# Dealing part of the cache gathers between later patches, with a search per block

**Profile.** How to read it: one execution, slowest core, us unless ns; L and a number is a source line. 1 busy time by engine, 2 the same in 40 slices (tenths; PEclk the granted TensorE clock), 3 DMA queues, 4 the chain that set the end, 5 groups by cost and what they waited for, 6 DMA issues and landing times.

```text
span 138.9 us, 2827 instructions
## 1 busy us (share of the span) xinstructions
PE 118.3 (85%) x874; PEld 85.6 (62%) x874; DVE 101.7 (73%) x246; ACT 91.3 (66%) x317; POOL 87.0 (63%) x88
## 2 busy tenths in 40 slices
PE   0059999999989999942879979999999999999972
PEld 0055234557579888821756658678776767877641
DVE  0689999906999899971388569977899676773842
ACT  3000957665476769871768886987869798787720
POOL 5599368877787778777787777878778770000000
PEclk9999999999999999996589999999999999999999
DMA  4995252233333387931020211121110211010102
GB/s 131 428 371 146 38 151 76 76 110 111 97 106 98 92 189 197 367 119 43 22 70 15 58 33 29 24 71 48 46 42 5 85 28 43 5 38 0 44 1 76
DMA packets 9214, 12.92 MB, mean 93 GB/s; under 512 B 4605, under 2 KB 6801, under 8 KB 9008
## 3 DMA queue, kind: packets, MB, share of 16 engines
q0 software_dynamic: 3552, 6.12, 15.7%
q1 hardware_dynamic: 5088, 3.97, 9.6%
q10 hardware_dynamic: 560, 2.65, 5.7%
HBM read 13.96 MB, written 2.36 MB: 118 GB/s over the span
## 4 chain that ended last, share of the span: by engine, by line
PE 33%; POOL 31%; issue 17%; DVE 8%; ACT 4%; DMA 4%; POOLq 0%; ACTq 0%; DVEq 0%
POOL hist L361 23%; PE bank L949 8%; PE bank L1005 4%; PE bank L988 4%; PE bank L931 4%; PE bank L947 4%; POOL hist L373 3%; PE bank L973 3%; DMA ints_sb<-ints 2%; PE bank L965 2%; DMA hist<-new_rows,patch_idx 2%; PE bank L927 2%; ACT qbd L486 2%; ACT PTbd L500 1%; POOL w_sb L345 1%
## 5 line engine op out<-in xcount | busy, mean ns | idle before, releaser
L361 POOL DMA_INDIRECT hist<-cache,hist_idx x32 | 33.6, 1049 | 12.4 <-issue 9.4
L373 POOL DMA_INDIRECT hist<-new_rows,patch_idx x32 | 33.2, 1037 | 9.7 <-issue 9.7
L474 ACT ACTIVATE shared<-bank,negmax 128x160 f32<-128x160 f32 x64 | 24.6, 389 | 10.0 <-DVE negmax L724 9.1
L724 DVE TENSOR_REDUCE negmax<-bank 128x2 f32<-128x320 f32 x32 | 15.7, 490 | 14.0 <-PE bank L949 13.6
L949 PE MATMUL bank<-shared,qbd 128*128 128x160 f32 x128 | 23.7, 310 | 0.0
L949 PEld LDWEIGHTS bank<-shared,qbd 128*128 128x128 f32 x128 | 20.3, 200 | 0.1
L464 ACT COPY shared<-bank 128x384 f32<-128x384 f32 (+2 forms) x36 | 15.8, 441 | 4.0 <-PE bank L927 3.5
L474 ACT ACTIVATION_READ_ACCUMULATOR shared<-bank,negmax 128x1 f32 x64 | 12.6, 196 | 0.0
L931 PE MATMUL bank<-cst,shared 128*128 128x128 f32 x64 | 12.3, 273 | 0.0
L927 PE MATMUL bank<-cst,hist 128*128 128x128 f32 x32 | 9.5, 298 | 2.8 <-DMA hist<-new_rows,patch_idx 2.8
L947 PE MATMUL bank<-maskr,sel_sb 128*128 128x320 bf16 x32 | 10.1, 315 | 1.8 <-ACT qbd L486 1.5
(11 more groups left out here) (137 smaller groups left out, 255.1 us busy)
## 6 DMA issues: line engine op xcount, KB each, us to landing
xT_sb<-xT ACTq DMA_DIRECT2D x1, 1024.0 KB, 7.7
new_rows<-qkv SPq DMA_DIRECT2D x4, 256.0 KB, 4.8
out<-res SPq DMA_DIRECT2D x8, 128.0 KB, 1.7
low_sb<-low SPq DMA_DIRECT2D x1, 640.0 KB, 7.3
cst<-const ACTq DMA_DIRECT2D x1, 533.5 KB, 4.0
Wqkv_sb<-WqkvT ACTq DMA_DIRECT2D x1, 512.0 KB, 10.7
hist<-cache,hist_idx POOLq DMA_INDIRECT x32, 2.8
sel_sb<-select ACTq DMA_DIRECT2D x1, 512.0 KB, 6.0
```

Of the source, the lines that this page charges most:

```text
L361: nc.gpsimd.indirect_dma_start(hist[:, b, :], None, cache, bass.IndirectOffsetOnAxis(ap=hist_idx[:, b:b + 1].bitcast(U32), axis=0)).then_i ...
L373: nc.gpsimd.indirect_dma_start(hist[:, b, :], None, new_rows, bass.IndirectOffsetOnAxis(ap=patch_idx[:, b:b + 1].bitcast(U32), axis=0), bo ...
L474: nc.scalar.activation(Pr[:, n % 8, h, :], S_ps[n % 2][:, h, :], ACT.Exp, bias=negmax[:, n % 4, h:h + 1], accum_out=esum[:, g % 2, HH * j ...
L724: nc.vector.tensor_reduce(negmax[:, n % 4, :], S_ps[n % 2], AX_X, ALU.max, negate=True).then_inc(v_max, 1)
```

**Timings so far.**

- median of 3 runs: 141.83 us (140.63 to 142.01)
- profiled execution: 140.67 us, its span 138.9 us
- TensorE busy (matmul): 118.3 us, 85%
- VectorE busy: 101.7 us, 73%
- ScalarE busy: 91.3 us, 66%
- GpSimd busy: 87.0 us, 63%
- chain that ended last: TensorE 33%, GpSimd 31%, issue 17%, VectorE 8%
- gathers on that chain: 23% of the span

**Task.**

```python
# x: 32 batches x 32 tokens x 256; each x = x + f(x)
x = x + low_rank(x, W_base, Wt, A, B_w, Wp, scaling, adapter_idx)   # base product + adapter per batch
x = x + einsum('bct,bcd->bdt', x, w1[subjects])                     # 32 x 32 table per batch
x = x + einsum('bct,bcd->bdt', x, w2[conditions])                   # the same with another table
q, k, v = x @ Wq.T, x @ Wk.T, x @ Wv.T; q, k = rope(rms(q)), rope(rms(k))   # 8 heads, 4 groups of 32
k_blocks = k_blocks.at[blk, :, off, :].set(k)                       # new rows into blocks of 16 rows
v_blocks = v_blocks.at[blk, :, off, :].set(v)
k_all, v_all = k_blocks[block_tables], v_blocks[block_tables]       # 257 blocks per batch
p = softmax(where(pos - 128 < kpos <= pos, q @ k_all.T * SCALE, -inf))
x = x + (p @ v_all) @ Wo.T
```

**Modification.** Of the 32 gathers, 20 are issued ahead of the first patch; two more follow each of the first six tiles of patches. The search goes by block rather than by row: cached block numbers of a lane are compared with those of all batches (`near`), and the order of rows is kept within a block. A block gather of each batch's last block, stored behind the table of new rows, serves the rows of the first block that nobody wrote. ScalarE's 40 distance instructions are gone. The angles and the rotation tables are made by GpSimd instead of VectorE. z is computed in two halves of the array's columns, the low-rank products in two halves of its rows, and the tables M as 32 x 32 products rather than padded 128 x 128. The warm-up products stand at the start, on ones. The mask is made on the core instead of loaded, the low-rank weights come in two loads, and the k and q normalisation is multiplied in after the rotation.

```diff
-FIRST, EACH = 16, 3
+EARLY, LATE = 20, 2
@@ sync
-            sp.dma_start(low_sb[:], low).then_inc(s_low, 16)
+            sp.dma_start(low_sb[:, 0:LOW_A], low[:, 0:LOW_A]).then_inc(s_lowA, 16)
             sp.dma_start(Wb_sb[:], WbT.rearrange("p (c n) -> p c n", c=C)).then_inc(s_wb, 16)
+            sp.dma_start(low_sb[:, LOW_A:], low[:, LOW_A:]).then_inc(s_lowB, 16)
...
+            sp.wait_ge(s_blk, 16)
+            sp.dma_start(new_rows[TOK:TOK + EXTRA].rearrange("(b r) n -> b (r n)", r=BLOCK), last_blocks[:]).then_inc(s_ext, 16)
@@ gpsimd
+            link(nc.gpsimd.tensor_scalar(turns[:], turns[:], MAGIC, MAGIC, ALU.add, ALU.subtract))
+            for part in TWO_PI:
+                link(nc.gpsimd.tensor_scalar(cycles[:], turns[:], -part, None, ALU.mult))
+                link(nc.gpsimd.tensor_tensor(ang[:], ang[:], cycles[:], ALU.add))
+            link(nc.gpsimd.tensor_scalar(ang[:, :, 0, :], ang[:, :, 0, :], float(np.pi / 2), None, ALU.add))
+            nc.gpsimd.tensor_scalar(ang[:], ang[:], PI_SAFE, -PI_SAFE, ALU.min, ALU.max).then_inc(g_ang, 1)
...
+            pool.wait_ge(v_idx, 1)
+            gather_blocks(2, last_blocks[:], slice(0, B))
...
-            pool.wait_ge(v_idx, 1)
-            for b in range(B):
+            pool.wait_ge(v_scale, 1)
+            pool.wait_ge(a_sin, 1)
+            for w in range(2):
+                for table, scale, fn in ((rot_same, plus1, 0), (rot_cross, cross1, 1)):
+                    nc.gpsimd.tensor_tensor(free(table[:, 0, w, :], (2 * HD, TILES), (HALF, 2), (1, HALF)),
+                                            free(cossin[:, 0, fn, :], (2 * HALF, TILES), (0, 2), (1, HALF)),
+                                            free(scale[:, w, :], (0, TILES), (HALF, 2), (1, HALF)), ALU.mult).then_inc(g_rot, 1)
+            for b in range(EARLY):
                 gather(b)
             pool.wait_ge(v_patch, 1)
+            nc.gpsimd.memset(PTbd, 0.0).then_inc(z_PTbd, 1)
+            pool.wait_ge(s_ext, 16)
             pool.wait_ge(s_new, 16 * (TILES // 2))
             for i in range(TILES):
                 patch(i)
+                for b in range(EARLY + LATE * i, min(EARLY + LATE * (i + 1), B)):
+                    gather(b)
@@ scalar
-            distances(range(FIRST))
-            for i in range(TILES):
-                act.wait_ge(p_x1, i + 1)
-                nc.scalar.copy(x1[:, i, :], x1_ps[i % 3]).then_inc(a_x1, 1)
-                distances(range(FIRST + EACH * i, min(FIRST + EACH * (i + 1), NCOL)))
+            for k in range(PAIRS):
+                for half in range(2):
+                    act.wait_ge(p_x1, 2 * k + half + 1)
+                    nc.scalar.copy(x1[:, k + PAIRS * half, :], x1_ps[2 * (k % 2) + half]).then_inc(a_x1, 1)
+                if k == 1:
+                    act.wait_ge(g_ang, 1)
+                    nc.scalar.activation(cossin[:], ang[:], ACT.Sin).then_inc(a_sin, 1)
+                    nc.scalar.activation(unread[:], eps[:], ACT.Sqrt)
+                if k == 2:
+                    act.wait_ge(p_M, 1)
+                    act.wait_ge(z_M, 1)
+                    for j in range(BT):
+                        rows = slice(T * j, T * j + T)
+                        nc.scalar.copy(M_sb[rows, :, T * j:T * j + T], M_ps[rows, :, :]).then_inc(a_M, 1)
@@ vector (the search, cut)
+            for m in range(3):
+                last = nc.vector.scalar_tensor_tensor(out=near[:, m, :], in0=all_ps, scalar=looked[:, m:m + 1], in1=order[:],
+                                                      op0=ALU.is_equal, op1=ALU.mult)
...
+            link(nc.vector.tensor_tensor(rows_best[:], free(from_row[:], (0, 3), (B, BLOCK), (1, B)),
+                                         free(step01[:], (B, 3), (0, BLOCK), (1, B)), ALU.mult))
+            link(nc.vector.tensor_tensor(rows_best[:], rows_best[:], free(near[:, 0, 2 * B:], (RUNS * B, 3), (0, BLOCK), (1, B)),
+                                         ALU.add))
+            dve.wait_ge(p_z, 1)
+            nc.vector.tensor_tensor(zm[:].rearrange("p (b t) -> p b t", t=T), z_ps[:, :].rearrange("p (b t) -> p b t", t=T),
+                                    free(mask0[:], (1, B // 2), (0, T)), ALU.mult).then_inc(v_zm, 1)
...
@@ tensor
+            pe.wait_ge(z_ones, 1)
+            for _ in range(5):
+                nc.tensor.matmul(bank[7][:, :], ones[:], free(ones[:], (0, 4), (1, P)), start=True, stop=True)
...
+            for c in range(C):
+                for h in range(2):
+                    last = nc.tensor.matmul(z_ps[ER * h:ER * h + ER, :], AW_sb[:, c, :], xT_sb[:, c, 512 * h:512 * h + 512],
                                             start=(c == 0), stop=(c == C - 1))
-            for _ in range(5):
-                nc.tensor.matmul(bank[1][:, :], cv("ident"), xT_sb[:, 0, 0:512], start=True, stop=True)
```

More of the change, by code:

```diff
@@ L66 @@
 PI_SAFE = 3.1415925
-FIRST, EACH = 16, 3
+PAIRS = TILES // 2
+EXTRA = B * BLOCK
+TABLE = TOK + EXTRA
+EARLY, LATE = 20, 2
 CONST = {}
 _at = 0
-for _name, _n in (("ident", P), ("slot", SLOTS), ("look", LOOK), ("target", 3), ("offset", NCOL),
-                  ("t", 1), ("inv", HALF), ("same", P), ("pick", 4 * TILES), ("adapter", 1),
-                  ("order", RUNS * B), ("key", WINDOW), ("group", P), ("t_eye", T),
+for _name, _n in (("ident", P), ("slot", SLOTS), ("target", 3), ("t", 1), ("inv", HALF), ("same", P),
+                  ("pick", 4 * TILES), ("adapter", 1), ("order", RUNS * B), ("in_block", 2 * BLOCK),
+                  ("extra", 1), ("fall", 2 * BLOCK), ("group", P), ("t_eye", T),
                   ("q_scale", HD), ("k_scale", HD), ("scaling", 1)):
@@ L99, in constants @@
     put("slot", np.arange(SLOTS)[None])
-    put("look", np.arange(LOOK)[None])
-    put("target", (p // B)[:, None] + 4 * np.arange(3)[None] - BACK)
-    put("offset", np.concatenate([np.repeat(p[:, None], B, 1), np.repeat(WINDOW + p[:, None] % T, TILES, 1)], 1))
+    q = p[:, None] // B
+    put("target", np.concatenate([2 * q - BACK, 2 * q + 1 - BACK, q], 1))
     put("t", (p % T)[:, None])
@@ L107, in constants @@
     put("pick", (p[:, None] // B == rb[None] // TILES) & ((p[:, None] % B) // BT == rb[None] % TILES))
-    put("adapter", (p // R)[:, None])
+    put("adapter", (p % ER // R)[:, None])
     i, b = np.arange(RUNS * B) // B, np.arange(RUNS * B) % B
-    put("order", (T * b + BLOCK * i)[None] + BIAS - 0.5)
-    put("key", np.arange(WINDOW)[None])
+    put("order", (T * b + BLOCK * i)[None] + BIAS)
+    put("in_block", np.arange(2 * BLOCK)[None] % BLOCK - BIAS)
+    first = NONE + 0.0 * p[:, None]
+    put("extra", (TOK + BLOCK * (p % B))[:, None] - first)
+    put("fall", first + 2 * BLOCK * q + BLOCK * (np.arange(2 * BLOCK)[None] // BLOCK) + BIAS)
     put("group", p[:, None] // HD == p[None] // HD)
@@ L134, in dram, with cond_resid_kernel @@
     return bass.AP(tensor=ap.tensor, offset=ap.offset, ap=[list(d) for d in dims])
-def cond_resid_kernel(nc, ints, const, low, xT, WbT, W1T, W2, WqkvT, WoT, cache, band, select,
+def cond_resid_kernel(nc, ints, const, low, xT, WbT, W1T, W2, WqkvT, WoT, cache,
                       new_rows, w1_rows, w2_rows, out):
@@ L151, in cond_resid_kernel @@
         low_sb = sb("low_sb", [P, LOW_W])
-        lens_dyn = sb("lens_dyn", [64, 1])
-        xT_sb = sb("xT_sb", [P, C, TOK])
+        early = sb("early", [P, 8 * (HH * KEYS + STEP_W + T)])
+        xT_sb = early[:, 0:C * TOK].rearrange("p (c n) -> p c n", c=C)
+        w1_sb, w2_sb = (early[0:B, at:at + T * T] for at in (C * TOK, C * TOK + T * T))
+        w1_at = C * TOK + 2 * T * T
+        w1_own, w2_own = (early[:, at:at + TILES * T].rearrange("p (i c) -> p i c", c=T) for at in (w1_at, w1_at + TILES * T))
         Wb_sb = sb("Wb_sb", [P, C, D])
@@ L156, in cond_resid_kernel @@
         Wo_sb = sb("Wo_sb", [P, HH, D])
-        maskr = sb("maskr", [P, KEYS], BF16)
-        sel_sb = sb("sel_sb", [P, B, P], BF16)
+        sel_sb = sb("sel_sb", [P, BT, P], BF16)
+        bad = sb("bad", [P, TILES, KEYS], BF16)
+        spare = sb("spare", [P, TILES * WINDOW])
+        ahead = spare[:].bitcast(I32).rearrange("p (i k) -> p i k", i=TILES)
+        last_bad = sb("last_bad", [P, TILES])
+        shifted = sb("shifted", [P, TILES])
         slot0 = sb("slot0", [P, 1], I32)
@@ L169, in cond_resid_kernel @@
         inblk = sb("inblk", [P, NCOL], I32)
[L170 to L184, removed]
+        inblk_rb = sb("inblk_rb", [P, 1], I32)
+        inblk_f = sb("inblk_f", [P, 1])
+        place = sb("place", [P, TILES], I32)
+        slot_of = sb("slot_of", [P, TILES], I32)
+        off_of = sb("off_of", [P, TILES], I32)
+        hit = sb("hit", [P, RUNS, TILES])
+        block_of = sb("block_of", [P, TILES])
+        order = sb("order", [P, RUNS * B])
+        from_row = sb("from_row", [P, BLOCK, B])
+        near = sb("near", [P, 3, RUNS * B])
+        step01 = sb("step01", [P, 3, B])
+        search = sb("search", [P, 3 * BLOCK * B + TILES * RUNS * B])
```

(154 more changed lines are left out.)

286 lines of the change are left out of this document (113 added, 173 removed).

**After the run.** The edit cost 2.8% of the run time.

The changed kernel takes 145.29 us (median of 4 runs, 144.81 to 145.88), the kernel before 141.28 us (median of 4, 140.63 to 142.01). The ratio is 1.0285, 95% interval 1.0207 to 1.0363: slower by about 4 us. The profiled execution has a span of 143.0 us, against 138.9 us before.

What follows compares the result with a forecast made beforehand. GpSimd was taken to bound the front, TensorE the back; with dealt gathers GpSimd's tiles outlast the loop's. Seventh tile 7.7 us late less 5.6 us slack lifts the span from 138.9 to 141 us, time 143.0 us, range 138.5 to 147.5.

Steps and rivals of the forecast that it cites:

- GpSimd bounds the front, TensorE the back: Kernel before: GpSimd's gathers set the first patch, nothing earlier in the prologue helps; then TensorE's loop, 8.05 us a tile.
- Gathers wait for the tables: Prologue: gathers stand behind GpSimd's rotation tables, sine and fourth x1 copy (21 us), so the first comes at 25 us.
- The dealt tile costs GpSimd 9.2 us, more than the loop's 8.05: First six tiles: patches of 6.6 us plus two gathers of 1.3 us make 9.2 us a tile on GpSimd.
- Seventh tile 7.7 us late, 5.6 us of slack: Seventh tile's patches start at 109 instead of 101.52 us; slack takes 5.6 us, about 2 us show at the end.
- The way to the other side: Prologue: x1 and the sine some 5 us earlier, gathers starting near 20 us, time 138.5 us; faster had chance 0.30.
- the expected gain: Front: 12 fewer gathers ahead and new-row stores done near 50 us put the first patch at 54 us, 7 us earlier.

**Why the prediction was right.**

**The main cause.** The changed kernel is slower because GpSimd, which issues every indirect DMA one behind the other, begins its gathers 10.2 us later: at 28.19 us instead of 17.98 us. The gathers now stand behind angles and rotation tables that GpSimd computes itself, and the tables wait for a sine that waits for the prologue. GpSimd has no gap after that, and between its first gather and the seventh tile's first patch lies the same work in both kernels, 83.5 and 83.4 us. So that patch is issued 10.0 us later. In the kernel before it was issued 101.52 us into the span and wasn't needed at once; 5.9 of the 10.0 us were swallowed by that slack, and the span grew by 4.1 us, from 138.9 to 143.0 us. With only the tables put back on VectorE the gathers began at 21.80 us and the kernel took 139.22 us, 6.1 us less than the changed one. So 6.4 of the 10.2 us are shown by a run to be the tables and their wait. The other 3.8 us stand in the trace as the angles and one block gather ahead of the gathers on GpSimd; no run took those away. The indices of the gathers were ready at 8.45 us, against 17.70 us before, so in the changed kernel only what GpSimd had to do and wait for first held them back.

**How large a loss was forecast.** The prediction put the time at 143.0 us, 1.2 us above the 141.83 us of the kernel before, in a range from 138.5 to 147.5 us that holds gains as well as losses. The loss measured was 4.0 us. The path was right, and slower was the likeliest outcome it named, but only at 0.45; the loss it named was about a third of the one that came.

**GpSimd bounds the front, TensorE the back: right.** In the kernel before, the first patch followed the last gather. TensorE's loop took 8.05 us a tile against 6.7 us for GpSimd's patches, though over the first three tiles TensorE still waited for patches. That nothing earlier in the prologue could help holds for the stores of new rows; the gathers themselves had waited 2.99 us for their indices.

**Gathers wait for the tables: right, under-sized.** The fourth copy of x1 was put at 21 us and ended at 22.5 us. The sine and the four products on GpSimd were left 2.7 us (25 less 21 and 1.28 for the table load) and took 4.4 us (23.78 to 28.19), 3.7 of them the products, one of which took 1.44 us. The first gather was put at 25 us and came at 28.19 us. The fourth copy was 1.5 us late; TensorE had stood 2.15 us for a product (zm) that VectorE made only behind two large products of its search. The twenty gathers and the clearing were given 29 us and took 28.4 us (56.54 - 28.19), so the first patch came at 56.54 us, not 54.

**The dealt tile costs GpSimd 9.2 us, more than the loop's 8.05: right.** It measured 9.17 us ((111.55 - 56.54) / 6). With the dealt gathers left out, a tile took 6.7 us, the loop was TensorE's again, and the span fell to 134.7 us.

**Seventh tile 7.7 us late, 5.6 us of slack: right in kind.** It came 10.0 us late, since the first patch was 2.5 us later than forecast, and the slack was 5.9 us (10.0 less the 4.1 us by which the span grew). The 2.5 us less 0.3 us more of slack make up the difference between the 143.0 us forecast and the 145.29 us measured.

**The way to the other side was priced right.** Had the gathers begun near 20 us, the time was to be 138.5 us; with the tables back on VectorE they began at 21.80 us, and it was 139.22 us.

**An earlier first patch is worth nothing by itself.** It came 4.8 us earlier than before, and the end 4.1 us later. With 26 gathers ahead of it instead of 20 it came 7.7 us later and the kernel took 146.83 us, 1.5 us more; with all 32 ahead, 15.1 us later, 151.40 us in one run. In both, the seventh tile's first patch moved by less than 0.7 us. With 32 ahead, what ended last was the loop, 77.7 us behind the first patch, as long as in the kernel before (77.6 us). Without dealing, the whole late start showed at the end (151.40 us against 141.28 us of the kernel before, 10.1 us); dealing brought 6.1 us of it back (145.29 us).

**Where the expected gain went.** The lighter search and the shorter prologue were real: the last store of new rows was issued at 42.0 us instead of 54.9 us. But in the kernel before that store wasn't what the first patch waited for, and in the changed one it was ready long before GpSimd was. The dealing needs those early rows: put alone into the kernel before, it left GpSimd idle for 12.56 us until the stores had landed, and the kernel took 147.02 against 142.05 us.

The Trainium skill, in "GPSIMD Engine Reference", section "Engine selection", holds that GpSimd is about half as fast as VectorE on elementwise work with two inputs. This case agrees: a product for the rotation tables took 0.72 to 1.44 us on GpSimd and 0.41 to 0.48 us on VectorE in the kernel before. Also, "DMA: Bandwidth & Descriptors", section "SWDGE vs HWDGE vs iDMA", says that a DMA issued from GpSimd has its descriptors computed by software on that engine. That fits the 0.95 us of busy time, with 0.30 us of gap, that most gathers took on GpSimd here.

**What to carry to other kernels.**

Add up the engine that issues indirect DMAs from its first issue to the last one that somebody waits for; in these runs reordering within that sum moved the first consumer, not the last. What shortens such a kernel is an earlier first issue, fewer issues, or arithmetic taken off that engine, and two sums (issues, and the consumer's loop from the first delivery) say about which of them ends last; the second must be taken at the pace at which the first deliveries really come. Before work is dealt into a later stage, see that the engine won't stand still in the earlier one.

**What the runs showed of the hardware that was not expected.**

**GpSimd arithmetic that was slow while VectorE ran large products.** In the timeline of GpSimd of the changed kernel two instructions of one shape differ by a factor of six (a third of that shape, at 8.87 us, took 0.92 us):

```profile
8.51 0.30 POOL L370 TENSOR_SCALAR turns<-ang 128x128 f32<-128x128 f32 x1
...
16.37 1.92 POOL L376 TENSOR_SCALAR ang<-ang 128x128 f32<-128x128 f32 x1
```

During the second, VectorE ran a large product of the search (timeline of VectorE):

```profile
15.71 2.19 DVE L639 TENSOR_TENSOR search<-from_row,step 128x1536 f32<-128x1536 f32 x1
17.93 1.76 DVE L641 TENSOR_TENSOR search<-search,near 128x1536 f32<-128x1536 f32 x1
```

The two end within half a microsecond of each other (17.90 and 18.29 us). GpSimd's next instruction did the same beside the second product (19.95 and 19.69 us). The slow one took 1.92 us in every trace of a form of the changed kernel, with VectorE's work in the same order each time, so the cause was not tested apart; the Trainium skill names one in "GPSIMD Engine Reference", section "Key points": the two engines share their way to SBUF, and VectorE's instructions with two SBUF inputs contend.

**Products in halves of the array ran together.** z, eight records of 128x512 through 64 columns, took 4.47 us in the kernel before and 1.94 us in two halves of the columns. Each record lasts 0.59 us in the median in both; they start about 0.55 us apart before and about 0.2 us apart after. The Trainium skill gives up to a factor of two for this ("TensorEngine Tiling (Array Packing)", section "Theoretical Speedup"); the measured 2.3 is more, so the halves aren't all of the difference.

**A low mean clock that lay largely in idle time.** The mean granted clock was 0.940 in the changed kernel and 0.909 with all 32 gathers ahead of the first patch, against 0.974 in the kernel before. In the changed kernel TensorE was idle for 7.87 us before the first patch landed. The stretches around and behind that (us, then busy time and instructions of TensorE, its weight loads, VectorE, ScalarE, GpSimd, then the granted clock, the busy share of the DMA engines and GB/s) show half speed, 1.2 GHz, in the first and a mixture in the second:

```profile
56.00:64.00 8.00, 3.33 (x12) 2.55 (x13) 0.85 (x3) 2.04 (x5) 6.31 (x7) 0.50 0.11 29
64.00:72.00 8.00, 4.43 (x22) 3.62 (x22) 3.90 (x9) 3.98 (x17) 6.14 (x7) 0.71 0.24 70
```

A transposition took 0.48 us there and 0.27 us at the full 2.4 GHz. With all 32 gathers ahead TensorE was idle for 21.52 us, and the granted clock was 0.50 from 56 to 72 us, where it ran no product at all. In the 13 us from about the first transposition of new keys on, the clock was 0.80 there (74.5 to 87.5 us) and 0.76 in the kernel before (64 to 77 us), and the loops took 77.7 and 77.6 us from the first patch. So a lower mean over the whole run did not mean a slower loop, and these runs do not show what a low clock in the loop costs: in the changed kernel it was 0.63 over the first 13 us of the loop (59.4 to 72.4 us), but TensorE waited for patches in that stretch.
